# A vision transformer block: the value sums of global attention packed in 320 columns, and the final product split over two row halves and two banks

### What is the reference?

```python
q = jnp.einsum('bnd,ed->bne', x, Wq)
k = jnp.einsum('bnd,ed->bne', x, Wk)
v = jnp.einsum('bnd,ed->bne', x, Wv)
energy = jnp.einsum('bqd,bkd->bqk', q, k)
scaling = jnp.asarray(x.shape[-1] ** (-0.5), x.dtype)
att = jax.nn.softmax(energy, axis=-1) * scaling
out = jnp.einsum('bqk,bkv->bqv', att, v)
```

### Which lines change?

`un` keeps 320 columns, with both halves of the partitions in use, so one copy of 128 partitions takes the place of two of 64, and the zeros are no longer written. The final product becomes six products of 64 rows, each on its half of the array: two pairs of 128 queries and one of 64. They go to two banks. The first signal, which is given behind the fourth product, stands for bank `upper` (tiles 3 and 4), the second for `lower` (tiles 0 to 2). The factor 1/8 goes into `wvx` once, and `close` works on one bank after the other. The plan of the banks gets new durations.

```diff
-        un = cut(UTOK)
+        un = cut(HF)
...
-        WRITES = {"E": 2, "M": 2, "L": 1, "Q": 1, "T": 1, "F": 1, "V": 0}
+        WRITES = {"E": 2, "M": 2, "L": 1, "Q": 1, "T": 1, "F": 2, "V": 0}
...
-        LAST_NS = {"E": 136, "V": 270, "M": 4, "Q": 276, "T": 140, "F": 1005, "L": 100}
+        LAST_NS = {"E": 136, "V": 270, "M": 4, "Q": 276, "T": 140, "F": 560, "L": 100}
...
-                        act = max(act, step_end[i - 1, TILES - 1] + 100) + 910
+                        act = max(act, step_end[i - 1, TILES - 1] + 100) + 455
...
-                            k = 5
+                            k = (5, 7)[part]
...
-                    if kind == "M" and part == 1:
+                    if kind in ("M", "F") and part == 1:
...
-                        dve, end = start + 1490, start + 930
+                        dve, end = start + (500, 1110)[part], start + (500, 580)[part]
...
                 if i >= 1:
-                    a.wait_ge(S["job_computed"], job_of["F", i - 1, 0, 0] + 1)
-                for hf in range(2):
-                    r = slice(64 * hf, 64 * hf + 64)
-                    a.activation(un[r, HF * hf:HF * hf + HF], bank[4][r, 0:HF], ACT.Copy).then_inc(S["sums_copied"], 1)
+                    a.wait_ge(S["job_computed"], job_of["F", i - 1, 0, 1] + 1)
+                a.activation(un, bank[4][:, 0:HF], ACT.Copy).then_inc(S["sums_copied"], 1)
...
             def finish(i):
-                t.wait_ge(S["sums_copied"], 2 * i + 2)
-                bk_ = freed("F", i, 0)
-                for j in range(UT):
-                    l = t.matmul(bk_[:, 66 * j:66 * j + 66], un[:, 128 * j:128 * j + 128], wvx[:, :], start=True, stop=True)
-                l.then_inc(S["job_computed"], 1)
+                t.wait_ge(S["sums_copied"], i + 1)
+                upper, lower = (freed("F", i, 0, part) for part in range(2))
+                lo, hi = slice(0, 64), slice(64, 128)
+                t.matmul(lower[:, 0:66], un[lo, 0:128], wvx[lo, :], start=True, stop=True)
+                t.matmul(upper[:, 0:66], un[hi, 64:192], wvx[hi, :], start=True, stop=True)
+                t.matmul(lower[:, 66:132], un[lo, 128:256], wvx[lo, :], start=True, stop=True)
+                t.matmul(upper[:, 66:132], un[hi, 192:HF], wvx[hi, :], start=True, stop=True).then_inc(S["job_computed"], 1)
+                t.matmul(lower[lo, 132:198], un[lo, 256:HF], wvx[lo, :], start=True, stop=True)
+                t.matmul(lower[hi, 132:198], un[hi, 0:64], wvx[hi, :], start=True, stop=True).then_inc(S["job_computed"], 1)
...
                 if k == 0 and i >= 1:
-                    t.wait_ge(S["sums_copied"], 2 * i)
+                    t.wait_ge(S["sums_copied"], i)
...
-                ch(v.tensor_copy(wvx[:, 0:64], bank[5][:, 128:192]))
+                ch(v.tensor_scalar(wvx[:, 0:64], bank[5][:, 128:192], float(C) ** -0.5, None, ALU.mult))
...
-                v.wait_ge(S["band_ordered"], 3 * NW)
-                ch(v.memset(un, 0.0))
...
             def close(i):
-                v.wait_ge(S["job_computed"], job_of["F", i, 0, 0] + 1)
-                pr = out_bank("F", i, 0)[:, 0:66 * UT].rearrange("p (t c) -> p t c", c=66)
                 a3_ = tk(att)
-                ch(v.reciprocal(rd.rearrange("p (t o) -> p t o", o=1), pr[:, :, 64:65]))
-                ch(v.tensor_scalar(rd, rd, float(C) ** -0.5, None, ALU.mult))
-                l = v.tensor_tensor(a3_, pr[:, :, 0:C], bc(rd.rearrange("p (t o) -> p t o", o=1), [128, UT, C]), ALU.mult)
-                l.then_inc(S["job_used"], 1)
-                v.wait_ge(S["job_used"], job_of["F", i, 0, 0] + 1)
+                rd3 = rd.rearrange("p (t o) -> p t o", o=1)
+                for part, tt, n in ((0, 3, 2), (1, 0, 3)):
+                    v.wait_ge(S["job_computed"], job_of["F", i, 0, part] + 1)
+                    pr = out_bank("F", i, 0, part)[:, 0:66 * n].rearrange("p (t c) -> p t c", c=66)
+                    ch(v.reciprocal(rd3[:, tt:tt + n, :], pr[:, :, 64:65]))
+                    v.tensor_tensor(a3_[:, tt:tt + n, :], pr[:, :, 0:C], bc(rd3[:, tt:tt + n, :], [128, n, C]), ALU.mult).then_inc(S["job_used"], 1)
+                v.wait_ge(S["job_used"], job_of["F", i, 0, 1] + 1)
                 hu = h[:, unit_tiles(i), :]
                 ch(v.tensor_tensor(hu, hu, a3_, ALU.add))
```

### What did one profiled run look like?

One profiled execution on the slowest core, in us unless ns is written; L12 is line 12 of the kernel. 1 busy time (PEld: TensorE's weight loads), 2 busy tenths in 40 slices (PEclk: granted clock), 3 DMA queues, 4 the chain that ended last, 5 costly groups with the idle time before them and its releaser, 6 DMA issues.

```text
span 1097.0 us, 25003 instructions
## 1 busy us (share of the span) xinstructions
PE 1007.7 (92%) x9895; PEld 604.0 (55%) x9895; DVE 787.3 (72%) x1650; ACT 659.6 (60%) x1448; POOL 219.2 (20%) x288
## 2 busy tenths in 40 slices
PE   4679999559999999999999999999999999999992
PEld 3467777424555555555555555555555555568872
DVE  6579999876777677777667766767676674139995
ACT  3678888316666666666666666666666667625430
POOL 2245544400000000000000000000000000016885
PEclk9899999859999999999999999999999999989966
DMA  9730000000000000000000000000000000011223
GB/s 144 85 41 3 3 3 4 2 1 1 1 2 1 1 2 1 1 1 1 1 1 1 1 1 1 1 1 1 1 1 1 1 1 1 1 40 35 67 67 71
DMA packets 48411, 16.38 MB, mean 15 GB/s; under 512 B 43880, under 2 KB 48040, under 8 KB 48296
## 3 DMA queue, kind: packets, MB, share of 16 engines
q1 hardware_dynamic: 48082, 14.38, 8.2%
q10 hardware_dynamic: 214, 0.41, 0.1%
HBM read 11.51 MB, written 6.49 MB: 16 GB/s over the span
## 4 chain that ended last, share of the span: by engine, by line
PE 66%; DVE 16%; ACT 8%; issue 5%; SPq 2%; DMA 1%; POOL 1%; ACTq 0%; DVEq 0%; POOLq 0%
PE banks L1017 25%; PE bank L1006 18%; PE bank L966 5%; ACT scr L766 5%; DVE scr L1252 3%; PE banks L1006 3%; DVE scr L1331 2%; PE bank L996 2%; PE bank L1069 2%; ACT scr L716 1%; DVE ln_q L1482 1%; DVE scr L1464 1%; ACT scr L746 1%; PE bank L880 1%; PE banks L843 1%
## 5 line engine op out<-in xcount | busy, mean ns | idle before, releaser
L766 ACT ACTIVATE scr<-bank,sc 128x320 f32<-128x320 f32 x861 | 386.8, 550 | 152.9 <-PE bank L1006 152.5
L1331 DVE TENSOR_REDUCE scr<-bank 128x1 f32<-128x512 f32 x513 | 321.5, 682 | 108.4 <-PE bank L966 92.2
L1017 PE MATMUL banks<-scr,xv 128*64 128x320 f32 x2000 | 316.2, 443 | 0.0
L1006 PE MATMUL bank<-scr,xt 128*128 128x320 f16 x1722 | 272.0, 301 | 1.7 <-DVE scr L1342 1.4
L1006 PEld LDWEIGHTS bank<-scr,xt 128*128 128x128 f16 x1722 | 160.2, 98 | 100.5 <-DVE scr L1331 18.4
L585 POOL TENSOR_TENSOR ln_s<-ln_s,nhalf 128x5 f32<-128x5 f32 x50 | 58.7, 1175 | 684.1 <-DVE ln_s L1124 623.5
L1017 PEld LDWEIGHTS banks<-scr,xv 128*64 128x64 f32 x2000 | 124.5, 136 | 123.7 <-ACT scr L766 32.4
L966 PE MATMUL bank<-xt,scr 64*128 64x512 f16 x513 | 95.2, 391 | 8.2 <-DVE scr L1331 5.3
L766 ACT ACTIVATE scr<-banks,sc 128x320 f32<-128x320 f32 x139 | 76.5, 550 | 20.2 <-PE banks L1006 20.1
L1252 DVE TENSOR_SCALAR scr<-scr,cs 128x320 f32<-128x320 f32 x160 | 72.1, 497 | 1.6 <-ACT scr L695 1.6
L1331 DVE TENSOR_REDUCE scr<-banks 128x1 f32<-128x512 f32 x87 | 59.3, 682 | 16.6 <-PE bank L966 16.5
(11 more groups left out here) (212 smaller groups left out, 1268.2 us busy)
## 6 DMA issues: line engine op xcount, KB each, us to landing
scr<-in_x SPq DMA_DIRECT2D x6, 756.0 KB, 8.4
tokens<-scr SPq DMA_DIRECT2D x20, 160.0 KB, 2.0
out<-tokens SPq DMA_DIRECT2D x55, 56.0 KB
scr<-in_experts SPq DMA_DIRECT2D x8, 128.5 KB, 2.1
scr<-in_x SPq DMA_DIRECT2D x2, 476.0 KB, 8.1
scr<-in_x SPq DMA_DIRECT2D x2, 280.0 KB, 6.3
cs<-in_cst ACTq DMA_DIRECT2D x1, 342.0 KB, 4.6
wt<-in_wts SPq DMA_DIRECT2D x1, 297.5 KB, 4.2
```

Source lines behind the costliest of these rows:

```text
L766: a.activation(p32[g % NP][:, HF * hf:HF * hf + HF], out_bank("E", i, k, hf)[:, 0:HF], ACT.Exp, scale=sc[:, 1:2]).then_inc(S["exp_ready"], 1)
L1006: l = t.matmul(bk_[:, 0:HF], xt[:, kt * 128:kt * 128 + 128], q[i % 3][:, HF * hf:HF * hf + HF], start=j == 0, stop=j == 1)
L1017: l = t.matmul(bank[4][64 * hf:64 * hf + 64, 0:HF], xv[:, kt, :], p32[s % NP][:, HF * hf:HF * hf + HF], start=k == 0, stop=k == TILES - 1)
L1331: v.tensor_reduce(mxk[i % 2][:, n // NKC, k:k + 1], out_bank("M", i, n, side)[:, 0:KC], AX.X, ALU.max).then_inc(S["job_used"], 1)
```

### What were the times without the change?

| what | before |
|---|---|
| time, median of 3 runs | 1097.63 us (1096.85 to 1099.47) |
| the profiled execution: own time; span | 1098.79 us; 1097.0 us |
| TensorE products (PE) | 1007.7 us busy, 92% of the span |
| VectorE (DVE) | 787.3 us, 72% |
| ScalarE (ACT) | 659.6 us, 60% |
| mean granted TensorE clock | 0.957 |
| chain that ended last | TensorE 66%, VectorE 16%, ScalarE 8% |

### What happened to the run time?

The edit saved 1.0% of the run time.

| | before | after |
|---|---|---|
| time, median | 1097.99 us (1096.85 to 1099.47) | 1086.57 us (1084.74 to 1088.28) |
| ratio | | 0.9895 (95% interval 0.9882 to 0.9908) |
| the profiled execution: own time; span | 1098.79 us; 1097.0 us | 1084.74 us; 1083.0 us |
| mean granted TensorE clock | 0.957 | 0.963 |

The kernel is faster by 11.4 us; the interval of the ratio, times 1097.99 us, is 10.1 to 13.0 us. The profiled execution of after is the fastest of its six, so the two traces lie 14.0 us apart. What is read from them has to be read by stretches, not from the ends.

A forecast was written before the change was run, and what follows sets the result against it. TensorE was taken to bound the global attention. 8.6 us from 19 units' products plus 0.9 us behind the last unit, less 1.0 us for the second bank, gave 8.5 us, to 1089 us, range 1085 to 1096 us.

The forecast's parts named there:

- TensorE is full in the middle, so what it saves comes out of the time: Global attention: a microsecond less on TensorE's queue comes out of the time one for one, unless another engine takes it up.
- A pair in two row halves costs what one product costs, 0.50 us saved, of which 0.45 us stays; 8.6 us for 19 units: Final product at a unit's edge: six passes replace ten, 0.76 for 1.26 us; turning between kinds of products may keep some.
- The copies at the inner edges bring nothing: ScalarE's copies at inner unit edges: two of 0.89 us together become one of about 0.45 us, covered by energies, no gain.
- About 0.9 us behind the last unit: Behind the last unit, where TensorE waits for the copies: about 0.9 us gained from copy and product together.
- VectorE's close, with more operations, costs nothing: Closing a unit: VectorE does four operations on two banks plus the sum, before three plus the sum; its slack covers it.
- 1 us taken back for the second bank: Each unit edge: a second bank taken can hold up energies or maxima, so 1 us was deducted in all.

### Why was the prediction right?

The forecast was 1089 us (1085 to 1096 us), faster, by a sum of 8.6 + 0.9 - 1.0 us; the measured time is 1086.57 us. The direction and the mechanism held. The main cause of the outcome is that the final product's 64-row halves run side by side on TensorE, which bounds the middle: with the same six products on one half of the array, which leaves the sums of half of the queries unused, the product went from 0.86 back to 1.30 us, a unit (640 queries through the 25 key tiles of their image) from 35.58 to 36.04 us, and the kernel took 1097.7 us.

That the forecast came within 2.5 us is in part luck. The product was priced 0.9 us too high and 1.0 us was taken back for a bank that cost nothing, which cancel; 0.65 us for the zeroing and 1.6 us behind the last product were not in the sum.

- *TensorE is full in the middle, so what it saves comes out of the time.* Right. The product fell by 0.40 us and the unit by 0.42 us, from 36.00 to 35.58 us.
- *A pair in two row halves costs what one product costs, 0.50 us saved, of which 0.45 us stays; 8.6 us for 19 units.* Right in kind, high in size: 0.40 us, 7.7 us for 19 units. The 0.50 us took 0.126 us for a pass, which is the mean of the old product with the turns at its two ends; passes of one kind follow each other at 0.11 us, with 128 rows as with 64, so four passes less are 0.45 us. The turns take 0.05 us of that, as allowed for: the step from 128 to 64 loaded columns is 0.21 us in place of 0.11 us, and the step to the next value step 0.16 us in place of 0.20 us. The pairs' loads start 0.01 us apart. The Trainium skill, "TensorEngine Tiling (Array Packing)", section Tiling Modes, says that different tiles can load weights and multiply in parallel; this trace agrees, with 0.86 us side by side against 1.30 us on one half.
- *The copies at the inner edges bring nothing.* Right: with the two copies of before put back, a unit took 35.61 us, against 35.60 us for a kernel with the short copy on the same chip.
- *About 0.9 us behind the last unit.* Right: 0.40 us from the last product, and about 0.45 us from the copy (TensorE's wait went from 0.98 to 0.54 us).
- *VectorE's close, with more operations, costs nothing.* Right: its 2 us more of busy time leave the unit at what the product saves.
- *1 us taken back for the second bank.* Wrong: the bank cost nothing. Over the 19 units, summed from starts, the maxima took 75.4 us before and after, and the energies 265.1 and 264.9 us.
- *Not in the sum: the zeroing.* It stood on VectorE's chain into the global part. Between the kernels with it and without, the way from `wvx` to the first energies was 39.1 and 38.4 us: about 0.65 us.

What follows from the code is therefore 8.3 us from the first product's start to the last one's (672.7 to 664.4 us; 7.7 us of it are the products, 0.45 us the last copy), 0.40 us in the last product and 0.65 us for the zeroing, in sum about 9.35 us. The measured 11.4 us (10.1 to 13.0 us) is more. Of the rest, 1.6 us lies behind the last product, where the clock stayed low longer in all three traces of kernels with 20 long products and shorter in five of kernels with 19 or 20 short ones. With that the sum is 10.9 us, inside the interval. The clock fell 1.5 to 1.8 us behind the last product in the three, and 2.6 to 4.0 us behind it in the five. Why is open, and whether the change causes it is not shown: with the last product alone made long again the stretch stayed at 8.2 us. The difference of the two traces ahead of the global part, 1.3 us up to the write of `wvx`, and that up to the first product, 0.9 us, moved from run to run of the other kernels and are not counted as an effect.

### What carries over to other kernels?

A product whose weights hold zeros in one half of the rows keeps the whole array for half of the work; packed, its two halves can run side by side on the array, and on a full TensorE the saving comes straight out of the time, once for each unit. Price a pass by the starts of passes in the middle of a run (0.11 us here) and not by the product's mean (0.126 us), and add something for each turn to another shape. A one-time zeroing or copy counts only where its engine is the one being waited for: here the zeroing cost 0.65 us once, and 19 of 20 longer copies cost nothing.

### What did the hardware show that was not expected?

- Two products that read the same 64 rows but write different column halves also ran side by side: both started at 431.29 us in the run with all products on one half, while the four of 128 columns ahead of them, of two passes each, followed one another at 0.22 us.
- An fp32 pass with 128 loaded and 66 streamed columns followed the one before it at 0.11 us with 128 rows, and at the same 0.11 us with 64 rows on one half alone.
- The step from a pass with 128 loaded columns to one with 64, on the same rows, took 0.21 us in place of 0.11 us.
- The length of the low-clock spell behind the global part went with the kernel (9.7 to 9.8 us against 8.2 us for the stretch, eight traces), though a single long product, the last, did not bring it back.
